# A gather/scatter graph layer on one core: products and first terms two tiles ahead, statistics spread over a step, 120 gathers ahead, sums kept in the rows

**Profile.** One profiled execution on the slowest core, in us unless ns is written; L12 is line 12 of the kernel. 1 busy time (PEld: TensorE's weight loads), 2 busy tenths in 40 slices (PEclk: granted clock), 3 DMA queues, 4 the chain that ended last, 5 costly groups with the idle time before them and its releaser, 6 DMA issues.

```text
span 750.2 us, 13642 instructions
## 1 busy us (share of the span) xinstructions
PE 574.7 (77%) x3922; PEld 406.0 (54%) x3922; DVE 596.4 (80%) x2624; ACT 370.1 (49%) x1494; POOL 540.3 (72%) x404
## 2 busy tenths in 40 slices
PE   4999985665676876987778788886797878888860
PEld 4666654443454645655556565655565656665430
DVE  7999995466775676886987899986998999998730
ACT  0345542244424678664545655645656534446530
POOL 3788886455555587778788888878878767767775
PEclk9999998687788899999998999999999999999995
DMA  8999999989833335444535455444455545544332
GB/s 272 287 326 339 331 361 323 319 296 327 307 101 81 70 54 122 79 92 69 109 52 100 92 86 95 96 81 95 82 95 96 92 78 78 86 57 82 35 36 25
DMA packets 56574, 108.89 MB, mean 145 GB/s; under 512 B 9339, under 2 KB 48264, under 8 KB 55684
## 3 DMA queue, kind: packets, MB, share of 16 engines
q0 software_dynamic: 34496, 25.72, 25.6%
q1 hardware_dynamic: 4416, 50.68, 18.7%
q10 hardware_dynamic: 17588, 31.62, 13.5%
HBM read 94.89 MB, written 64.61 MB: 213 GB/s over the span
## 4 chain that ended last, share of the span: by engine, by line
DVE 14%; DMA 13%; issue 10%; PE 9%; POOL 8%; ACT 7%; ACTq 0%; POOLq 0%
DMA out_dram<-acc,scatter_idx 11%; POOL out_dram L393 6%; DVE masked L481 4%; DVE part_sum L518 4%; PE pst L756 3%; PE pst L737 3%; DVE turned_hot L475 2%; POOL rows L372 2%; DVE same L537 2%; ACT acc L651 2%; DMA rows<-in_x_dram,dst_i 2%; DVE rows L518 2%; ACT scratch L603 2%; PE pst L764 1%; ACT scratch L595 1%
## 5 line engine op out<-in xcount | busy, mean ns | idle before, releaser
L393 POOL DMA_INDIRECT out_dram<-acc,scatter_idx x196 | 313.8, 1601 | 106.3 <-issue 53.7
L372 POOL DMA_INDIRECT rows<-in_x_dram,dst_i x196 | 224.4, 1145 | 96.4 <-issue 36.2
L737 PE MATMUL pst<-table_bits,turned_hot 128*128 128x198 f16 x1568 | 183.1, 267 | 84.0 <-DVE masked L481 61.1
L756 PE MATMUL pst<-bases_sb,h_turned 128*128 128x512 f32 x392 | 214.1, 629 | 0.0
L737 PEld LDWEIGHTS pst<-table_bits,turned_hot 128*128 128x128 f16 x1568 | 147.3, 105 | 113.6 <-issue 59.1
L518 DVE SCALAR_TENSOR_TENSOR part_sum<-pst,coef,part_sum 128x128 f32<-128x128 f32 x392 | 115.7, 343 | 96.2 <-ACT part_sum L641 89.3
L764 PEld LDWEIGHTS pst<-rows,same 128*128 128x128 f32 x392 | 73.0, 199 | 166.2 <-issue 152.1
L641 ACT ACTIVATE part_sum<-pst,coef 128x128 f32<-128x128 f32 x196 | 71.2, 363 | 183.4 <-PE pst L756 132.3
L481 DVE SCALAR_TENSOR_TENSOR masked<-iota_h,lo,pst 128x198 f32<-128x198 f16 x392 | 141.9, 415 | 20.9 <-PE pst L737 16.3
L764 PE MATMUL pst<-rows,same 128*128 128x128 f32 x392 | 82.7, 294 | 58.4 <-ACT acc L651 57.4
L651 ACT ACTIVATE acc<-pst,sum_scale 128x128 f32<-128x128 f32 x196 | 71.5, 365 | 58.5 <-DMA out_dram<-acc,scatter_idx 28.9
(11 more groups left out here) (71 smaller groups left out, 415.8 us busy)
## 6 DMA issues: line engine op xcount, KB each, us to landing
out_dram<-in_x_dram SPq DMA_DIRECT2D x46, 1000.0 KB
src_row<-src_rows ACTq DMA_DIRECT2D x25, 512.0 KB
edge_row<-edge_rows ACTq DMA_DIRECT2D x45, 256.0 KB
out_dram<-in_x_dram ACTq DMA_DIRECT2D x4, 1000.0 KB
rows<-in_x_dram,dst_i POOLq DMA_INDIRECT x196
out_dram<-acc,scatter_idx POOLq DMA_INDIRECT x196
rows<-edge_rows ACTq DMA_DIRECT2D x10, 175.0 KB
edge_row<-edge_rows SPq DMA_DIRECT2D x4, 256.0 KB
```

The lines of the kernel that those rows point to most:

```text
L372: pool.indirect_dma_start(row(t), None, x, bass.IndirectOffsetOnAxis(ap=dst_i[:, t:t + 1], axis=0)) \
L393: pool.indirect_dma_start(out, bass.IndirectOffsetOnAxis(ap=scatter_idx[:, t:t + 1], axis=0), acc[:, t % ACC_RING, :], None, compute_op=AL ...
L737: last = pe.matmul(pst[:, LOOK + t % 2, k * LO:(k + 1) * LO], turned_hot[:, g % 2, c, k * W + j * P:k * W + (j + 1) * P], table[:, c * LO: ...
L756: pe.matmul(pst[:, PRODUCT + t % 4, :], h_turned[:, g % 2, j, :], bases_sb[:].rearrange("d b f -> d (b f)"), start=True, stop=True).then_i ...
```

**Old kernel.**

| | us |
|---|---|
| median of 3 runs | 754.39 (753.51 to 755.52) |
| profiled execution | 752.15, span 750.2 |
| busy, of the span: VectorE (DVE) | 596.4 (80%) |
| TensorE (PE) | 574.7 (77%), granted clock 0.927 of full speed |
| GpSimd (POOL) | 540.3 (72%) |
| ScalarE (ACT) | 370.1 (49%) |

**Reference program.**

```python
# x: (100000, 128) f32; src, dst, edge_type: (25000,); dst is sorted; 50 types, 4 bases
h = relu(layernorm(x))
deg = segment_sum(ones, src)                      # how often a node stands in src
deg_inv = where(deg > 0, rsqrt(max(deg, 1)), 0)
norm = deg_inv[src] * deg_inv[dst]
hj_b = comps[type][:, :, None] * h[dst][:, None, :]
msg = einsum('ebd,bdf->ef', hj_b, bases) * alpha[type] * norm[:, None]
out = x + segment_sum(msg, src)                   # added to the row of src
```

**Change tried.** TensorE issues the product of tile t + 2 ahead of the sums of tile t, and ScalarE the first term of tile t + 2 ahead of the kept sums of step t; the statistics of a step, which stood behind its four tiles, are split into their two halves per group and dealt out over the four tiles. ScalarE writes the sums into the gathered rows themselves (`row(t)`), so that the ring of six and its wait for landed scatters are gone. The gathers ahead of the first scatter are 120 and no longer 108; those from the 57th on are paced by two small memsets of GpSimd each, with a wait for each, and no longer by the progress of the products and look-ups; the other 76 stand between the scatters, one in two of them. The ring of edge rows has five buffers and not four.

```diff
@@ -62,12 +63,11 @@
     TYPE_AT = [TILES - 1 - (TYPE_TILES - 1) * (TYPE_PARTS - 1 - i) for i in range(TYPE_PARTS)]
     TW = TYPE_TILES * P
 
-    EDGE_RING = 4
+    EDGE_RING = 5
     HOT_RING = 6
     TYPE_RING = 4
     SAME_RING = 3 * BATCH
     PART_RING = 7
-    ACC_RING = 6
 
 
     def look_until(step):
@@ -80,14 +80,11 @@
 
     SUM_STEP, SUM_RATE = 3, 5
 
-
-    HIST_GATHERS = 56
-    LOOK_GATHERS = HIST_GATHERS + 4 * FIRST_LOOK * GROUP // 3
-    FIRST_GATHERS = LOOK_GATHERS + 3 * GROUP * SUM_STEP
+    HIST_GATHERS, FIRST_GATHERS = 56, 120
 
 
     def gathers_until(t):
-        return min(TILES, FIRST_GATHERS + (7 * t + 9) // 10)
+        return min(TILES, FIRST_GATHERS + t // 2)
 
     def sums_until(step):
         return min(TILES, GROUP * max(0, step), max(0, step - SUM_STEP + 1) * SUM_RATE)
@@ -208,7 +205,7 @@
         carried = sb("carried", [P, 2, BATCH])
         sum_scale = sb("sum_scale", [P, TILES])
         scatter_idx = sb("scatter_idx", [P, TILES], I32)
-        acc = sb("acc", [P, ACC_RING, D])
+        beat = sb("beat", [P, 40])
 
         pst = ctx.enter_context(nc.psum_tensor("pst", [P, 8, BANK], F32))
         LOOK, TURNED, SUMS, PRODUCT = 0, 2, 3, 4
@@ -229,6 +226,7 @@
         row_table_ready = sem("row_table_ready")
         rows_stored = sem("rows_stored")
         idx_ready = sem("idx_ready")
+        beat_ended = sem("beat_ended")
         type_row_loaded = [sem(f"type_row_loaded{b}") for b in range(TYPE_RING)]
         edge_row_loaded = [sem(f"edge_row_loaded{r}") for r in range(EDGE_RING)]
         src_row_loaded = [sem(f"src_row_loaded{b}") for b in range(2)]
@@ -350,17 +348,16 @@
             pool.affine_select(out=later[:, 0:P], in_=later[:, 0:P], compare_op=ALU.is_ge, fill=0.0, base=0,
                                pattern=[[1, P]], channel_multiplier=-1).then_inc(ident_ready, 1)
 
+            beats = [0]
+
             def pace(t):
                 if 0 < t < HIST_GATHERS:
                     pool.wait_ge(hot_used, t * TILES // HIST_GATHERS)
-                elif HIST_GATHERS <= t < LOOK_GATHERS:
-                    pool.wait_ge(look_ps, (t - HIST_GATHERS) * FIRST_LOOK * GROUP // (LOOK_GATHERS - HIST_GATHERS) + 1)
-                elif LOOK_GATHERS <= t < FIRST_GATHERS:
-                    tile, part = divmod(t - LOOK_GATHERS, 3)
-                    if part == 0:
-                        pool.wait_ge(product_ready, tile + 1)
-                    else:
-                        pool.wait_ge(look_ps, FIRST_LOOK * GROUP + 2 * tile + part)
+                elif HIST_GATHERS <= t < FIRST_GATHERS:
+                    for _ in range(2):
+                        beats[0] += 1
+                        pool.memset(beat[:], 0.0).then_inc(beat_ended, 1)
+                        pool.wait_ge(beat_ended, beats[0])
 
             def gather(t):
                 g = t // GROUP
@@ -391,7 +388,7 @@
                     pool.wait_ge(scattered[t % 2], 16 * (t // 2))
                 pool.wait_ge(acc_ready, t + 1)
                 pool.indirect_dma_start(out, bass.IndirectOffsetOnAxis(ap=scatter_idx[:, t:t + 1], axis=0),
-                                        acc[:, t % ACC_RING, :], None, compute_op=ALU.add) \
+                                        row(t), None, compute_op=ALU.add) \
                     .then_inc(scattered[t % 2], 16)
 
         @block.vector
@@ -588,12 +585,14 @@
 
         @block.scalar
         def _(act):
-            def stats(g):
+            def row_sums(g):
                 act.wait_ge(row_gathered[g], 16 * GROUP)
                 for j in range(GROUP):
                     t = g * GROUP + j
                     last = act.activation(scratch[:, 0, j, :], row(t), ACT.Copy, accum_out=row_sum[:, t:t + 1])
                 last.then_inc(row_summed, 1)
+
+            def row_squares(g):
                 act.wait_ge(row_summed, g + 1)
                 t = slice(g * GROUP, (g + 1) * GROUP)
                 act.activation(less_mean[:, t], row_sum[:, t], ACT.Copy, scale=-1.0 / D).then_inc(mean_ready, 1)
@@ -604,6 +603,13 @@
                                           accum_out=squares[:, t:t + 1])
                 last.then_inc(row_squared, 1)
 
+
+            def stats_at(step, j):
+                a = STATS_BEFORE if step == 0 else stats_until(step - 1)
+                parts = [part for g in range(a, stats_until(step)) for part in ((row_sums, g), (row_squares, g))]
+                for part, g in parts[len(parts) * j // GROUP:len(parts) * (j + 1) // GROUP]:
+                    part(g)
+
             def keep_coef(i):
                 act.wait_ge(coef_ps, i + 1)
                 n = SPLITS * B
@@ -645,10 +651,7 @@
                 if t % BATCH == 0:
                     act.wait_ge(scatter_ready, t // BATCH + 1)
                 act.wait_ge(sums_ps, t + 1)
-                if t >= ACC_RING:
-                    u = t - ACC_RING
-                    act.wait_ge(scattered[u % 2], 16 * (u // 2 + 1))
-                act.activation(acc[:, t % ACC_RING, :], pst[:, SUMS, 0:D], ACT.Copy, scale=sum_scale[:, t:t + 1]) \
+                act.activation(row(t), pst[:, SUMS, 0:D], ACT.Copy, scale=sum_scale[:, t:t + 1]) \
                     .then_inc(acc_ready, 1)
 
             act.wait_ge(padded, 3)
@@ -665,13 +668,15 @@
                     keep_coef(i)
                     if i + TYPE_RING < TYPE_PARTS:
                         load_types(act, i + TYPE_RING)
-                stats(g)
+                row_sums(g)
+                row_squares(g)
             batch, edge, rooted = 2, EDGE_RING, 1
             root(0)
             relu(0)
             relu(1)
             keep_turned(0)
-            done_stats = STATS_BEFORE
+            for t in range(PAIR):
+                first(t)
             for k in range(GROUPS):
                 while edge < min(GROUPS, look_until(k) + 1):
                     load_edge_row(act, edge)
@@ -680,7 +685,8 @@
                     load_src_row(act, batch)
                     batch += 1
                 for j in range(GROUP):
-                    first(k * GROUP + j)
+                    if k * GROUP + j + PAIR < TILES:
+                        first(k * GROUP + j + PAIR)
                     for t in sums_at(k, j):
                         keep_sum(t)
                     if j == 0 and k + 1 < GROUPS:
@@ -690,9 +696,7 @@
                             rooted += 1
                     if j == 1 and k + 2 < GROUPS:
                         relu(k + 2)
-                for g in range(done_stats, stats_until(k)):
-                    stats(g)
-                done_stats = stats_until(k)
+                    stats_at(k, j)
             for t in range(sums_until(GROUPS - 1), TILES):
                 keep_sum(t)
 
@@ -764,7 +768,7 @@
                 last = pe.matmul(pst[:, SUMS, 0:D], same[:, t % SAME_RING, 0:P], row(t), start=True, stop=(t == 0))
                 if t >= 1:
                     last = pe.matmul(pst[:, SUMS, 0:D], same[:, (t - 1) % SAME_RING, P:2 * P],
-                                     acc[:, (t - 1) % ACC_RING, :], start=False, stop=True)
+                                     row(t - 1), start=False, stop=True)
                 last.then_inc(sums_ps, 1)
 
             pe.wait_ge(table_ready, CHUNKS)
@@ -773,11 +777,14 @@
             pe.wait_ge(coef_kept, TYPE_PARTS)
             pe.wait_ge(weights_loaded, 16 * 3)
             turn(0)
+            for t in range(PAIR):
+                multiply(t)
             for k in range(GROUPS):
                 if k + 1 < GROUPS:
                     turn(k + 1)
                 for j in range(GROUP):
-                    multiply(k * GROUP + j)
+                    if k * GROUP + j + PAIR < TILES:
+                        multiply(k * GROUP + j + PAIR)
                     todo = sums_at(k, j)
                     for t in todo[:1]:
                         add_same(t)
```

More of the change, by code:

```diff
@@ L15 @@
 GROUP = 4
+PAIR = 2
 EPS = 1e-5
```

**After the run.** Change in run time: -4.0%.

The kernel takes 725.33 us (median of 4 runs, 722.17 to 727.14) against 754.95 us before: ratio 0.9596, 95% interval 0.9544 to 0.9647. The profiled execution has a span of 722.5 us (750.2 before).

A forecast was written before the change was run, and what follows sets the result against it. The prediction held that GpSimd's queue nearly sets the end once the copies of x end at about 214 us, with VectorE second: 754 - 16 (gathers) - 25 (waits for sums) = 713 us, range 693 to 735.

The forecast's parts named there:

- 12 gathers fewer between the scatters: On GpSimd's queue: twelve gathers leave its path, 12 x (1.03 + 0.3) = 16 us gained.
- waits on late sums: On GpSimd from 214 us: 33.1 us of waits for kept sums, of which 25 us were taken as gained.
- the forecast's own 0.3 us: On GpSimd's queue: about 0.3 us of issue taken behind each scatter and each gather.
- what a gather costs on the path: On GpSimd between scatters: 1.03 us busy plus 0.3 us of issue per gather, 16 us for twelve.
- the paced gathers should just fit: On GpSimd: 64 gathers ahead, two memsets each, fit between the counts' end at 108 us and the copies' end.
- Its way to a slower end: Paced gathers run late, first scatter slips, ScalarE blocked in statistics starves VectorE: about 765 us; slower given 0.05.
- products and first terms two tiles ahead: On TensorE and ScalarE: should take away most of VectorE's 76.7 us of waits for late first terms.
- The forecast's own bound: On GpSimd: whatever VectorE gains, GpSimd can't use more than its own waits; 25 of 33.1 us for sums taken.
- its second limit: VectorE, said to lose 76.7 us to late first terms, as ScalarE waits 107.9 us for products in TensorE's order.
- waits for landings stay: On GpSimd: 19.5 us of waits for landings stay, since two scatters in flight remain the rule.

**Why the forecast of 713 us was right in direction and 12 us too low.**

The forecast held that GpSimd's queue of gathers and scatters sets the end, took 16 us off for 12 gathers fewer between the scatters and 25 us for waits on late sums, and came from 754 to 713 us (693 to 735). The kernel takes 725.33 us: 29.6 us were gained, where 41 had been forecast.

**The main cause: GpSimd's queue sets the end, and the change shortened it from 531.1 to 496.8 us.** The queue runs from the first scatter's start to the last one's end. With two small memsets added ahead of every scatter, an estimated 134 us of load (196 x 0.69 us, from 6.43 and 5.06 us for two scatters and a gather with and without them), the kernel took 842.67 us, 117.3 us more; the rest of the load took the place of waits that GpSimd had anyway (for sums from 14.0 us to none, for landings from 22.6 to 11.0). The queue before and after by its shares, in us ("sums" are a tile's results, which ScalarE keeps for the scatter; a "landing" is that of an earlier scatter):

| | before | after | difference | forecast |
|---|---|---|---|---|
| gathers and scatters, busy | 405.7 | 392.2 | -13.5 | -16 with their issue |
| issue between them | 67.8 | 68.3 | +0.5 | |
| waits for sums | 37.7 | 14.0 | -23.7 | -25 |
| waits for landings | 19.8 | 22.6 | +2.8 | 0 |
| start of the first scatter | 212.6 | 218.8 | +6.2 | 0 |
| sum (span: 750.2 to 722.5) | | | -27.7 | -41 |

The row of sums flatters the change: a wait that goes leaves the usual gap of 0.3 us or a wait for a landing. All idle time in the queue fell from 125.3 to 104.9 us, by 20.4 us. At the forecast's own 0.3 us, 3.6 of them are the gaps of the 12 gathers, so an estimated 17 us came from the waits, where 25 were taken. These 8 us and the 6.2 us of the later start, less 1 us that the gathers gave more, are the miss of 13 us in the profile.

**Right: what a gather costs on the path.** Twelve fewer took 13.5 us of busy time off the queue, and with some 3.6 us of gaps 17 us, where 16 were taken. With the gathers put back (108 ahead, 88 between the scatters) the changed kernel takes 736.1 us, 0.9781 of before (0.9725 to 0.9837); with only the gathers changed the old kernel takes 727.35 us, 0.9647 (0.9555 to 0.9739, two runs). By these ratios the gathers' change alone gives most of the gain, though the intervals touch. It and the rest overlap: 3.5% and 2.2% stand against 4.0% for both. The profiles show one overlap, in the waits for sums: 37.7 us before, 29.9 with only the gathers changed, 13.3 with all but the gathers, 14.0 with both.

**Wrong: "the paced gathers should just fit" ahead of the copies' end.** The 64 paced gathers, each behind two small memsets that GpSimd waits for, end at 218.5 us, past the 212.6 us at which the first scatter stood before (206.3 us in the changed kernel with the old gathers). That is a mis-sized term of the sum: +6.2 us where 0 was taken. The forecast had them start with the counts' end at 108 us; the trace after shows the counts' matmuls ending at 107.2 us, and GpSimd still behind with gathers paced by the counts until 113.6 us:

```profile
101.31 5.84 PE L727 MATMUL pst<-rows 128*128 128x198 f16 x52
...
112.66 0.95 POOL L369 DMA_INDIRECT rows<-in_x_dram,dst_i  x1 [0.30 <-issue]
113.60 0.34 POOL L359 MEMSET beat<- 128x40 f32 x2
114.22 0.96 POOL L369 DMA_INDIRECT rows<-in_x_dram,dst_i  x1 [0.27 <-POOL beat L359]
```

From the first paced gather at 114.22 us to the last at 217.56 they come 1.64 us apart on average. At that rate 64 of them started at 108 us would have ended at about 212 us, no later than the first scatter stood before; the late start is what the forecast missed. Its way to a slower end, in which the first scatter slips and ScalarE, standing in the statistics, starves VectorE anew, came about in part: VectorE does wait for look-ups so, and the kernel is faster all the same.

**Wrong: that products and first terms two tiles ahead would bring the waits for sums down.** (A first term is ScalarE's part of a tile's messages, to which VectorE adds the rest.) VectorE's waits for first terms did go, from 76.7 to 4.6 us, and 50.5 us of waits for look-ups took their place. With products and first terms put back to their own tile, and the rest of the change left in, the kernel takes 722.95 us (0.9602 of before, 0.9554 to 0.965), no slower at all; VectorE then waits 51.4 us for first terms again, and yet GpSimd waits 15.2 us for sums, as against 14.0. The forecast's own bound, that GpSimd can't gain more than its own waits, held; the cause it named for them did not, and VectorE, its second limit, set nothing. The look-ahead by itself, in the old kernel, was not run. An engine that runs ahead of the one that sets the end waits somewhere, and which line carries the wait says little: after, ScalarE waits 55.3 us in the statistics for gathers that stand behind scatters in GpSimd's order.

**What did bring the waits for sums down** is not one part. The new gathers are not needed for it (13.3 us without them). With the ring of six put back the kernel takes 725.06 us (0.965, 0.9587 to 0.9713), with the statistics behind the step's tiles 729.87 us (0.9677, 0.9613 to 0.9742). With either put back GpSimd waits 27.0 or 25.0 us for sums where it waits 14.0 with all, but 15 us for landings where it waits 22.6 with all: a scatter that is ready sooner waits longer for the last-but-one to land. By the ratios the spreading may be worth 6 us and doing without the ring 4, but the intervals overlap the whole change's; how the parts share the rest was not settled.

**Right: that waits for landings stay** (19.8 us before, 22.6 after). A scatter still waits for the last-but-one to land. In the chain of waits of after:

```profile
285.47 1.49 POOL out_dram L390
...
287.34 1.02 POOL rows L369
...
288.66 3.30 DMA out_dram<-rows,scatter_idx
```

A scatter occupies GpSimd for 1.57 us, and 3.30 us pass from its start to its landing. The Trainium skill, "Perfetto Trace Analysis", section "DMA Instruction — SWDGE (GPSIMD)", says that the profiler's end of such an instruction is the writing of the last descriptor, and not the end of the transfer; the trace agrees, with a record of 1.57 us and a landing after 3.30 us.

**What to carry to other kernels.**

Where one engine issues an indirect DMA per tile, add up its queue (busy time, the fixed gap behind each, true waits) from the first transfer that it must wait for to the last: where that sum, put behind its start, fills the span, it is the bound, and a gain elsewhere is worth no more than the queue's true waits. Work moved off that queue into an earlier stage pays only if it fits there, so size the earlier stage with the start and the spacing that it will really have. Test a suspected bound by loading it: a load that shows nearly in full settles it, while removing another engine's largest wait may show nothing.

**What the runs showed that had not been expected.**

The early gathers seem to have a rate that they must not pass while the copies run. With two small memsets ahead of each, a gather follows a gather after 1.57 us, with one memset of ten times the width after 1.68 us, and TensorE did 208 and 202 look-up matmuls between 140 and 206 us. With one small memset it is 1.37 us: TensorE did 40, its results reached VectorE and ScalarE from 3 to some 30 us late, and the kernel took 763.99 us (1.0134 of before). The DMA engines moved little more where that began (353 GB/s against 338 with two memsets, 120 to 140 us) and less later (300 against 323).

In the changed kernel with the old gathers, which wait for look-ups, the same kind of late result shows in small: gathers come as close as 1.25 us, VectorE waits 15.7 us for it between 106 and 206 us, at most 3.8 us at a time, and a gather then waits as well. So the wait for look-ups, which the change took away, may have kept the rate in bounds; that was not tested.

With one small memset TensorE's granted clock averaged 0.56 of full speed from 140 to 206 us, close to its lower level of 1.2 GHz, after pauses between look-ups; half the speed alone would not bring 208 matmuls down to 40. What holds the results up, no run here shows. So the second memset, with which the first scatter starts 6 us late, also keeps the kernel from losing 39 us.

A small memset that is waited for costs GpSimd about 0.15 us between gathers (1.57 against 1.28 us from gather to gather, for two) and about 0.35 us ahead of a scatter (6.43 against 5.06 us for two scatters and a gather, with four memsets).
